# Residual additions written to two shifted halves only, with two orders moved and fillers in the first attention

### Which function is being tuned?

```python
x = L0_attn_x                                   # (4, 512, 128) f32
xn = _layernorm(x, axis=-1)
s = attn0(xn)            # 16 heads of 8, keys and values through a latent of 32, softmax over all 512
g = silu(stack(xn))
return x + s * g

def stack(x):            # DEPTH = 6, HEADS = 16, DIM_HEAD = 64, WINDOW = 32
    for i in range(DEPTH):
        x = attn_layer(shift_tokens(x), Wqkv[i], q_scale[i], k_scale[i], Wo[i]) + x
        x = ffn_layer(shift_tokens(x), ln_g[i], ln_b[i], W1[i], b1[i], W2[i], b2[i]) + x
    return x

def shift_tokens(t):     # the upper half of the channels comes from the token before
    a, s = jnp.split(t, 2, -1)
    s = jnp.pad(s, ((0, 0), (1, 0), (0, 0)))[:, :-1]
    return jnp.concatenate([a, s], -1)

def attn_layer(x, Wqkv, qs, ksc, Wo):      # window and the one before, causal, rotary with scale
    q, k, v = heads(x @ Wqkv)
    q, k = rotary(l2norm(q) * qs), rotary_inv(l2norm(k) * ksc)
    return local_attention(q, k, v) @ Wo

def ffn_layer(x, g, bln, W1, b1, W2, b2):
    xn = (x - mu) / jnp.sqrt(var + 1e-05) * g + bln
    a, gate = jnp.split(xn @ W1 + b1, 2, -1)
    return a * jax.nn.gelu(gate, approximate=False) @ W2 + b2
```

### Which lines change?

The third, unshifted write of each residual sum (to xT) stays only in the four FIXED parts, and in the last two parts xT is written as two halves. Elsewhere the next addition reads the residual from the shifted tile. On VectorE the mark G0 moves from behind the four n of one item to ahead of them (as G0+), and T0+ likewise; on ScalarE ce and v change places. TensorE gets six matmuls ahead of the first score tile and one behind each tile of groups 0 and 1; nothing reads what they write.

```diff
--- before.py
+++ after.py
@@ -62,14 +62,14 @@
         "O0a O0b H0 O1a H1 O1b H2 S0 D S1 Ua Qa Qb Ka Kb Ub Va Vb Na Nb",
         "O0a O0b Ka Kb O1a O1b Qa Qb Z S0 S1 Ya Yb Va Vb C Na A Nb",
         "O0a O0b H0 O1a H1 O1b H2 S0 D S1 Qa Qb Ka Kb Va Vb Na Nb"),
-    ACT=("E1 Z v ce L r",
+    ACT=("E1 Z ce v L r",
          "G g0 g1 g2 X E0 q sq k sk E1 v r k+ sk+ q+ sq+ E0+ E1+",
-         "v ce L r",
+         "ce v L r",
          "G g0 g1 g2 X Z E0 q sq k sk E1 v r k+ sk+ q+ sq+ E0+"),
-    DVE=("T1 w0 cq w1 y t0 t1 hq hk d d d d n n ck s s T0+ n n n n",
-         "G0 G1 T1 G2 w0 z w1 cq t0 u hq n n hk ck t1 n n n n T0+ s s",
-         "T1 w0 cq w1 y t0 t1 hq hk d d d d n n ck s s T0+ n n n n",
-         "G0 G1 T1 G2 w0 z w1 cq t0 hq n n hk ck t1 n n n n T0+ s s"),
+    DVE=("T1 w0 cq w1 y t0 t1 hq hk d d d d n n ck s s T0+ G0+ n n n n",
+         "G1 T1 G2 w0 z w1 cq t0 u hq n n hk ck t1 T0+ n n n n s s",
+         "T1 w0 cq w1 y t0 t1 hq hk d d d d n n ck s s T0+ G0+ n n n n",
+         "G1 T1 G2 w0 z w1 cq t0 hq n n hk ck t1 T0+ n n n n s s"),
     POOL=("n0 n1 uq uk jq jk n0+ W",
           "uq uk jq n1 jk W n0+",
           "n1 uq uk jq jk W n0+",
@@ -212,6 +212,7 @@
             sem(n) for n in ("c_mm", "c_sq", "var_mm", "var_ln", "var_ex", "vr", "xn_ok", "hb_mm", "hb_ok"))
         ss_ln, ss_ex, mean_ok = (sem(n) for n in ("ss_ln", "ss_ex", "mean_ok"))
         h_mm, g_ok, h_ok, z_mm, z_add = sems("h_mm", HN), sems("g_ok", HN), sems("h_ok", HN), sem("z_mm"), sem("z_add")
+        xt_ok = sem("xt_ok")
         f_g, f_p, f_tr, f_o, st = (sem(n) for n in ("f_g", "f_p", "f_tr", "f_o", "st"))
 
         block = ctx.enter_context(nc.Block())
@@ -244,6 +245,10 @@
         def place(i):
             part, g = i // 2, i % 2
             return part, g, i % 2, *windows(part)
+
+        def fixed_upto(part):
+
+            return sum(p in FIXED for p in range(part + 1))
 
         def items_upto(part):
             return 2 * part + 2
@@ -517,14 +522,19 @@
                 keep_busy(part, 1)
                 pe.wait_ge(xf_lo, part + 1)
                 pe.wait_ge(xf_hi, part + 1)
-                need(pe, z_add, part)
+                need(pe, z_add, fixed_upto(part - 1))
+                if part + 1 < PARTS:
+                    pe.wait_ge(xa_lo, part + 2)
+                    pe.wait_ge(xa_hi, part + 2)
+                else:
+                    pe.wait_ge(xt_ok, 2)
                 mm(bF[1][:, 0:(e - qa) * W], centre, xf[:, W * qa:W * e]).then_inc(c_mm, 1)
 
             def variance(part):
                 _, qa, e = windows(part)
                 keep_busy(part, 1)
                 pe.wait_ge(c_sq, part + 1)
-                pe.wait_ge(y_add, part + 1)
+                need(pe, y_add, fixed_upto(part))
                 if part == 0:
                     pe.wait_ge(mean_ok, 2)
                 mm(bF[0][:, 0:(e - qa) * W], mean_all[:], xsq[:, 0:(e - qa) * W]).then_inc(var_mm, 1)
@@ -672,6 +682,8 @@
             pe.wait_ge(a_k3, 48)
             for t in range(2):
                 norms(0, t)
+            for _ in range(6):
+                mm(bank(3)[:, 0:256], centre, const_sb[:, 0:256])
             pe.wait_ge(a_st[0], 32)
             pe.wait_ge(a_qst[0], 48)
             pe.wait_ge(init_a, 5)
@@ -688,6 +700,8 @@
                         l0_weigh(j - MT + EARLY)
                     elif g >= 2 and j:
                         l0_weigh(8 * (g - 2) + j - 1 + EARLY)
+                    elif g < 2:
+                        mm(bank(3)[:, 0:128], centre, ident)
             for n in range(16 + EARLY, 32):
                 l0_weigh(n)
             l0_pv(7, 0)
@@ -867,7 +881,7 @@
             for i in range(-1, ITEMS + 3):
                 in_order(i, ORDER["ACT"], steps, begin, end)
 
-            act.wait_ge(z_add, PARTS)
+            act.wait_ge(xt_ok, 4)
             act.activation(gate, xT[:, S - NQ:S], ACT.Silu).then_inc(f_g, 1)
 
         @block.vector
@@ -1049,20 +1063,26 @@
                 col = a[64:128, W * START:W * START + 1]
                 v.tensor_scalar(col, col, flag_sb[64:128, 0:1], None, ALU.mult).then_inc(done, 1)
 
+            def halves_of(part, a, c, n, q):
+
+                if a is None:
+                    return xT[64:128, c:c + n], xT[0:64, c:c + n]
+                return a[64:128, q + 1:q + n + 1], a[0:64, q:q + n]
+
             def add_y(part):
                 _, qa, e = windows(part)
-                n, c = (e - qa) * W, OFF + W * qa
+                n, c, q = (e - qa) * W, OFF + W * qa, W * qa
                 v.wait_ge(y_mm, part + 1)
                 need(v, c_mm, part)
                 fix = part in FIXED
-                v.tensor_tensor(xf[64:128, W * qa + 1:W * e + 1], bF[0][64:128, 0:n], xT[64:128, c:c + n],
-                                ALU.add).then_inc(yf if fix else xf_hi, 1)
-                v.tensor_tensor(xf[0:64, W * qa:W * e], bF[0][0:64, 0:n], xT[0:64, c:c + n], ALU.add).then_inc(xf_lo, 1)
+                hi, lo_ = halves_of(part, None if fix or part < 2 else xa, c, n, q)
+                v.tensor_tensor(xf[64:128, q + 1:q + n + 1], bF[0][64:128, 0:n], hi, ALU.add).then_inc(yf if fix else xf_hi, 1)
+                v.tensor_tensor(xf[0:64, q:q + n], bF[0][0:64, 0:n], lo_, ALU.add).then_inc(xf_lo, 1)
                 if fix:
                     hold_start(part, xf, yf, xf_hi)
-                v.wait_ge(xf_hi, part + 1)
-                v.wait_ge(xf_lo, part + 1)
-                v.tensor_tensor(xT[:, c:c + n], bF[0][:, 0:n], xT[:, c:c + n], ALU.add).then_inc(y_add, 1)
+                    v.wait_ge(xf_hi, part + 1)
+                    v.wait_ge(xf_lo, part + 1)
+                    v.tensor_tensor(xT[:, c:c + n], bF[0][:, 0:n], xT[:, c:c + n], ALU.add).then_inc(y_add, 1)
 
             def deviations(part):
                 _, qa, e = windows(part)
@@ -1100,23 +1120,28 @@
 
             def add_z(part):
                 _, qa, e = windows(part)
-                n, c, p = (e - qa) * W, OFF + W * qa, NPAR * (part // 2) + 4
+                n, c, q, p = (e - qa) * W, OFF + W * qa, W * qa, NPAR * (part // 2) + 4
                 v.wait_ge(z_mm, part + 1)
-                if part + 2 < PARTS:
-                    fix = part in FIXED
-                    if part % 2 == 0:
-
-                        v.wait_ge(v_mm, items_upto(part + 1))
-                    v.scalar_tensor_tensor(xa[64:128, W * qa + 1:W * e + 1], bF[1][64:128, 0:n], par_all[64:128, p:p + 1],
-                                           xT[64:128, c:c + n], ALU.add, ALU.add).then_inc(zf if fix else xa_hi, 1)
-                    v.scalar_tensor_tensor(xa[0:64, W * qa:W * e], bF[1][0:64, 0:n], par_all[0:64, p:p + 1],
-                                           xT[0:64, c:c + n], ALU.add, ALU.add).then_inc(xa_lo, 1)
-                    if fix:
-                        hold_start(part, xa, zf, xa_hi)
+                fix = part in FIXED
+                if not fix:
+                    v.wait_ge(xf_hi, part + 1)
+                    v.wait_ge(xf_lo, part + 1)
+                hi, lo_ = halves_of(part, None if fix else xf, c, n, q)
+                last = part + 2 >= PARTS
+                if not last and part % 2 == 0:
+
+                    v.wait_ge(v_mm, items_upto(part + 1))
+                to_hi, to_lo = halves_of(part, None if last else xa, c, n, q)
+                v.scalar_tensor_tensor(to_hi, bF[1][64:128, 0:n], par_all[64:128, p:p + 1], hi,
+                                       ALU.add, ALU.add).then_inc(zf if fix else xt_ok if last else xa_hi, 1)
+                v.scalar_tensor_tensor(to_lo, bF[1][0:64, 0:n], par_all[0:64, p:p + 1], lo_,
+                                       ALU.add, ALU.add).then_inc(xt_ok if last else xa_lo, 1)
+                if fix:
+                    hold_start(part, xa, zf, xa_hi)
                     v.wait_ge(xa_hi, part + 3)
                     v.wait_ge(xa_lo, part + 3)
-                v.scalar_tensor_tensor(xT[:, c:c + n], bF[1][:, 0:n], par_all[:, p:p + 1], xT[:, c:c + n],
-                                       ALU.add, ALU.add).then_inc(z_add, 1)
+                    v.scalar_tensor_tensor(xT[:, c:c + n], bF[1][:, 0:n], par_all[:, p:p + 1], xT[:, c:c + n],
+                                           ALU.add, ALU.add).then_inc(z_add, 1)
 
 
             chains = {}
```

### What did one profiled run look like?

The page is one execution under the profiler, slowest core; times in us unless marked ns, Lnnn a source line. Parts: engine busy times, 40 slices in busy tenths (PEclk is TensorE's granted clock), DMA queues, the critical chain, the costliest instruction groups (busy, mean ns, idle before and its releaser), DMA issues.

```text
span 511.3 us, 20864 instructions; the slowest of 8 cores (498.0 to 511.3 us)
## 1 busy us (share of the span) xinstructions
PE 423.6 (83%) x8861; PEld 320.2 (63%) x8861; DVE 382.0 (75%) x870; ACT 272.5 (53%) x824; POOL 274.0 (54%) x183
## 2 busy tenths in 40 slices
PE   3845988968988979987988889889888888987895
PEld 1610324757766768766767677677666767776674
DVE  5659673586978965988958979779787897769843
ACT  3210456717666535666635675466645557565533
POOL 6442002457738736737729657377573955549510
PEclk9975599978999968999979999899999989999889
DMA  7753000110111101111111121011211112000000
GB/s 175 168 103 113 1 2 2 33 32 19 51 44 31 48 19 32 49 44 38 41 32 35 37 68 49 21 45 35 71 48 33 38 30 71 18 3 3 3 3 12
DMA packets 20267, 21.72 MB, mean 42 GB/s; under 512 B 2033, under 2 KB 18720, under 8 KB 20128
## 3 DMA queue, kind: packets, MB, share of 16 engines
q1 hardware_dynamic: 19960, 19.74, 14.3%
q10 hardware_dynamic: 216, 0.66, 0.8%
HBM read 18.67 MB, written 0.52 MB: 38 GB/s over the span
## 4 chain that ended last, share of the span: by engine, by line
PE 40%; DVE 37%; issue 11%; ACT 7%; DMA 4%; POOL 1%; SPq 0%; DVEq 0%; ACTq 0%
PE PS L377 39%; ACT temps L770 4%; DVE temps L983 3%; DVE root_t L915 3%; DVE root_t L912 3%; DVE kr L974 3%; DVE qr L974 2%; DVE mx L1201 2%; DVE temps L1023 2%; DVE temps L1013 2%; DVE oT L1043 2%; DVE rk_row L1002 2%; DMA kst<-oT 2%; DVE ss_t L990 2%; DMA kst<-kst 1%
## 5 line engine op out<-in xcount | busy, mean ns | idle before, releaser
L1249 POOL TENSOR_TENSOR temps<-temps,rot_sb 128x768 f32<-128x768 f32 (+5 forms) x48 | 100.0, 2104 | 79.6 <-ACT temps L747 79.6
L770 ACT ACTIVATE temps<-temps,low 128x64 f32<-128x64 f32 x256 | 85.6, 339 | 42.7 <-DVE low L1016 42.7
L377 PE MATMUL PS<-V,temps 32*32 32x64 f32 x4064 | 71.4, 217 | 12.8 <-DVE temps L1023 11.3
L377 PE MATMUL PS<-xa,slab 128*128 128x192 f32 (+5 forms) x384 | 77.2, 354 | 4.0 <-DVE xa L1050 1.8
L377 PEld LDWEIGHTS PS<-V,temps 32*32 32x32 f32 x4064 | 60.6, 106 | 29.3 <-DVE temps L1023 15.9
L747 ACT ACTIVATE temps<-PS,par_all 128x768 f32<-128x768 f32 (+5 forms) x48 | 42.0, 874 | 63.5 <-PE PS L377 47.5
L377 PEld LDWEIGHTS PS<-xa,slab 128*128 128x128 f32 x384 | 66.1, 206 | 9.3 <-DVE V L954 3.1
L1258 POOL TENSOR_TENSOR kr<-kr,temps 128x768 f32<-128x768 f32 (+5 forms) x24 | 41.8, 1743 | 35.9 <-DVE kr L974 29.2
L1258 POOL TENSOR_TENSOR qr<-qr,temps 128x768 f32<-128x768 f32 (+5 forms) x24 | 43.0, 1790 | 23.0 <-DVE temps L983 23.0
L1277 POOL TENSOR_TENSOR oT<-oT,rd_row 128x384 f32<-128x384 f32 (+4 forms) x48 | 46.5, 979 | 9.4 <-DVE rd_row L1035 9.2
L770 ACT ACTIVATION_READ_ACCUMULATOR temps<-temps,low 128x1 f32 x256 | 48.9, 191 | 0.0
(11 more groups left out here) (124 smaller groups left out, 724.5 us busy)
## 6 DMA issues: line engine op xcount, KB each, us to landing
slab<-qkv SPq DMA_DIRECT2D x40, 192.0 KB, 2.3
wo_sb<-wo SPq DMA_DIRECT2D x10, 256.0 KB, 2.9
w_sb<-w SPq DMA_DIRECT2D x6, 341.0 KB
slab<-qkv SPq DMA_DIRECT2D x1, 1536.0 KB, 10.6
rot_sb<-rot SPq DMA_DIRECT2D x1, 896.0 KB, 12.3
w_sb<-w SPq DMA_DIRECT2D x6, 128.0 KB
kst<-kst SPq DMA_DIRECT2D x2, 288.0 KB
wo_sb<-wo SPq DMA_DIRECT2D x1, 512.0 KB, 5.1
```

Source lines behind the costliest of these rows:

```text
L377: return pe.matmul(o, l, r, start=start, stop=stop, **k)
L770: n = act.activation(seg, seg, ACT.Exp, bias=low[:, par, p, w:w + 1], scale=-1.0, accum_out=psums[:, par, p, w:w + 1])
L1249: pool.tensor_tensor((uq, uk)[t][:, :, 0:n], (qE, kE)[t][:, :, 0:n], rot_sb[:, 2 * t + 1:2 * t + 2, W * ka:W * e].broadcast_to([128, GP, n ...
```

### How fast was the old version?

| | |
|---|---|
| three runs | 512.37, 510.5, 516.39 us, median 512.37 |
| profiled execution, own time | 513.48 us |
| span of its slowest core (core 6) | 511.3 us |
| spans of the eight cores | 498.0 to 511.3 us |
| granted TensorE clock, eight cores | 0.925 to 0.958 |
| busy, core 6 | PE 423.6 us (83%), DVE 382.0 (75%), POOL 274.0 (54%), ACT 272.5 (53%) |
| chain that ended last | PE 40%, DVE 37%, issue 11%, ACT 7%, DMA 4%, POOL 1% |

### What was predicted before the run?

The prediction took the layers as bound by TensorE and VectorE taking turns, 40% and 37% of the chain. Its terms gave 512.4 - 6.5 - 2.5 - 1.1 = 502.3 us; it predicted 502.5 us, range 494 to 511.

### What happened to the run time?

Faster: a run takes 3.9% less time than it did.

The changed kernel takes 493.18 us (median of 4 runs, 490.63 to 494.64) beside 511.44 us for the kernel before (median of 4 runs, the three above and one of 509.72 us); the ratio is 0.9612, 95% interval 0.9518 to 0.9705. That is 18.3 us by the medians and 3.9% by the ratio. The kernel before, run again beside the experiments, had medians of 512.96 us (for the first four) and 513.08 us (for the last two).

What follows compares the result with a forecast made beforehand.

Steps and rivals of the forecast that it cites:

- The moved marks take away TensorE's waits, 6.5 us: In the layers, gated products and output transposes run ahead of four norm steps; a quarter of 26.6 us waits saved, 6.5 us.
- The norm chain comes later by 0.5 us, so only a part is kept: On VectorE, the norm chain feeding the weights comes up to 0.5 us later, one reason for counting only a quarter.
- the rival by which the kernel would slow to 518 us: Norm chain delayed 0.4 to 0.5 us in most items, waits only move, clock not raised: about 518 us; slower chance 0.08.
- The fillers, 2.5 us: In the first attention's second stretch, a higher TensorE clock saves up to about 5 us; 2.5 us counted.
- The third copies, 1.1 us: On VectorE, 4.6 us of third additions go; a third, 1.5 us, counted, less 0.4 us at the end: 1.1 us.
- The extra half write at the end: At the very end, one more half write of xT on VectorE costs 0.4 us.

### Why the direction was right and the gain nearly twice the forecast

The forecast was 502.5 us (494 to 511), 9.9 us less than before; the kernel took 493.18 us, ratio 0.9612 (0.9518 to 0.9705), 18.3 us less. The main cause of the gain is one moved mark: VectorE's first gated product of each part (G0), put ahead of the four norm steps. With that mark alone moved in the kernel before, the time was 497.59 us, ratio 0.9632 (0.9537 to 0.9726); with all moved marks and nothing else 491.12 us, ratio 0.9598 (0.953 to 0.9665).

- *The moved marks take away TensorE's waits, 6.5 us.* The mechanism was right and the size was the step that failed: alone they saved about 4%, some 20 us. The forecast took a quarter of the 26.6 us of two waits, for the gated products and for the transposed outputs, as time. In truth the wait for the gated products, 17.2 us in 14, fell to 8.4 with the marks alone, and the layers at a full clock shortened by 9.4 us (348.3 to 338.9; each is the sum, over the eleven stretches between the parts' first additions, of the shortest among the eight cores, called the full-clock sum).
- *What the forecast left out: a wait of TensorE can cost the clock behind it.* The sum dealt with the clock only in the first attention. In the layers of the kernel before, TensorE idled 2.63 us for the gated product, and the granted clock then stood at 0.50 for some 13 us; that stretch took 41.3 us on this core and 35.5 us on one where the clock stayed at 1.00 behind an equal gap. As the time is that of the slowest core, such drops count in full: it lost 13.6 us over the full-clock sum before, 3.7 us after. These 9.9 us stand beside the 8.4 us by which the forecast fell short. They go with the moved marks: in the mean of the eight cores this loss was 8.6 us before, 8.2 with the copies alone gone, 10.5 with the fillers alone and 1.3 with the marks alone, and with G0 alone moved it was 1.6 us on the six cores that kept off the 0.81 level. With T0 alone moved it was 4.3 us, though the gaps for the gated products were as long as before (up to 2.6 us); that trace is of the fastest of its ten executions. That a drop follows a gap is seen in the trace, and that a gap doesn't always bring one; no run lengthened a gap alone, so that it is the shorter gap that saves the clock is argued, not shown.
- *Both marks were treated alike.* They aren't. G0 moved alone shortened the layers at a full clock by 8.0 us. T0, the transpose of the attention's outputs, moved alone took 3.2 us off its wait and shortened them by 0.5 us, and the time stayed where it was (ratio 0.9968, 0.9897 to 1.0038): most of it went into the waits for the squares and for the shifted feed-forward input, 1.8 and 1.1 us more. The third order, ScalarE's squares of the centred input (ce) ahead of the values (v), has no term in the forecast and no run of its own; the wait for the squares was 3.2 us before and with G0 alone, and 0.9 us with all marks moved, so the swap may hold some of the remaining 1.4 us of the 9.4.
- *The norm chain comes later by 0.5 us, so only a part is kept.* It does come later: VectorE's wait for GpSimd's weights grew from 2.5 us in 3 times to 10.4 us in 17. That was the rival by which the kernel would slow to 518 us; the layers at a full clock got shorter all the same, so what the delay cost was less than what the earlier steps saved. How much it cost by itself was not measured.
- *The fillers, 2.5 us.* Wrong in size. Alone, they raised the clock in two stretches of the first attention (to 0.50 to 0.66 and 0.68 to 0.87 over the cores, from 0.50 and 0.54 to 0.73) and brought the layers' start forward by 0.5 us in the mean of the cores, with a time of 520.75 us; in the whole change that start came at 132.1 us in the mean beside 131.8 us before. In the first of the two stretches VectorE, which takes the row maxima there, was busy 12.15 of 13 us on the slowest core before. What held back the second at the higher clock was not tried.
- *The third copies, 1.1 us.* Wrong. Alone they gave nothing at a full clock (348.0 us beside 348.3), and the time was 517.19 us, ratio 1.0149 (1.0057 to 1.0241). Behind the two copies looked at VectorE waited for ScalarE anyway; the wait grew by 0.34 and 0.46 us where copies of 0.42 and 0.36 us went. A third of the 4.6 us that they take on VectorE had been counted as time, because one of the two copies of a part runs beside a matmul. The extra half write at the end was counted right: the tail grew by 0.5 us.
- *Luck in the sum.* Its terms without the clock of the layers, 10.1 us, come near the 8.4 us by which the layers shortened at a full clock, but only because the marks were put too low (6.5 us for 9.4) and the fillers and copies too high.

What stays open is why the kernel with only the copies gone was slower than before, and whether the fillers help the whole change: without them four cores were as fast (484.8 to 488.9 us) and four ran about 160 us at a granted clock of 0.81 instead of 1.00.

### What carries over to other kernels?

Where engines follow fixed lists, look for the step that the busiest engine waits for longest and see what stands ahead of it in its engine's list; moving one short step (0.4 us) ahead of a chain of four was worth more here (8.0 us at a full clock) than taking 14 writes away (0.3 us). Then look at which step the engine will wait for next: moving T0 mostly handed its wait to the squares. Before counting a removed instruction, look at what its engine waits for next: at the two places read here that wait was for another engine, and it grew by about what was saved. Count a long wait of TensorE twice: for itself, and for the risk to the clock behind it on the core that is slowest. And before reading a gain off two slowest cores, look at the mean of all: the 2.6 us by which the layers seemed to start earlier were none.

### What did the runs show of the hardware that had not been expected?

- The clock's drop can cost more than the gap, and the same gap can go without one: 2.63 us idle, then some 13 us at 0.50 on core 6 with TensorE busy in every step, and no drop on core 7. With the gap at 1.53 us the same place kept 1.00 on core 6 and fell for about 7 us on core 1.
- A third level of the granted clock: 0.81, from 210 to 360 us on core 2, with TensorE busy 9.1 to 10 of every 10 us, in the run of marks and copies without fillers. It came to pairs of cores together, each time for 159 to 160 us: to 2 and 3 from 204 to 364 us, to 6 and 7 from 270 to 429 us, and with G0 alone moved to 4 and 5 from 269 to 428 us. The Trainium skill (TensorE: Matmul & The Clock Gate, Part 1) tells of a current limiter that takes a whole die to 13/16, 0.81, once three of its cores run dense matmuls. The level agrees; that it takes the whole die doesn't fit this run, where the mean clock was about 0.89 on cores 2, 3, 6 and 7, two of each die, and 0.96 on the other four. That it is this limiter is not shown.
